# A recommendation tower: another order of gram fills, copies and moves, and the gram of two tiles with one sample a product

### What is the reference?

```python
e = stack([tbl_f[ids[:, f]] for f in range(26)], axis=1)          # 512 x 26 x 128
combined = concatenate([dense[:, None, :], e], axis=1)            # 512 x 27 x 128
interactions = einsum('bfd,bgd->bfg', combined, combined)         # the gram of each sample
z = concatenate([dense, interactions[:, iu, ju]], axis=1)         # upper triangle: 351 pairs
h = concatenate([z, dense], axis=1)                               # 607
h = maximum(h @ W_top1 + b_top1, 0)                               # 512
h = maximum(h @ W_top2 + b_top2, 0)                               # 256
y = h @ W_top3                                                    # 1
```

### What does the change do?

- The gram of tiles 0 and 1 is made with one sample a product: 27 stationary and 27 moving columns, four samples side by side in the four column quarters of the array. A fill then has 32 products where it had 16. Tiles 2 and 3 keep two samples a product. The copies out of PSUM for tiles 0 and 1 read and write in another order, with the same number of elements.
- TensorE's order: fills and transposes stand in pairs, with four one-hot chunks between; one chunk of layer 1 comes between the last transposes of tile 2 and its first fill; layer 1 of tile 2 comes ahead of the fills of tile 3, which stand in one run.
- VectorE takes one evacuation and one copy of picked rows that ScalarE had, among its one-hots.
- The moves of tile 2 are issued on two queues, five by SyncE and three by ScalarE.

The diff (left out are the new semaphore and calls of the new wait helpers):

```diff
@@ -15,6 +15,7 @@
 PITCH = 32
 FILLS = 4
 RUN = P // QUADS // FILLS
+TILES_BY_SAMPLE = 2
 T_PER_BANK = 4
 T_BANKS = 2
 WARM_UP = 10
...
@@ -228,14 +230,30 @@
         out_written = sem("out_written")
 
         N_WEIGHT_DMAS = 4
-        ACT_EVACUATIONS = 2 * NQ
+        EVACUATED_BY_DVE = [NQ + 1] + list(range(2 * NQ, TILES * NQ))
+        COPIED_BY_DVE = A_PASSES - 2
 
         def wait_evacuated(engine, m):
 
-            if m >= ACT_EVACUATIONS:
-                engine.wait_ge(evacuated_dve, m - ACT_EVACUATIONS + 1)
+            by_dve = sum(d <= m for d in EVACUATED_BY_DVE)
+            if m in EVACUATED_BY_DVE:
+                engine.wait_ge(evacuated_dve, by_dve)
             elif m >= 0:
-                engine.wait_ge(evacuated_act, m + 1)
+                engine.wait_ge(evacuated_act, m + 1 - by_dve)
+
+        def wait_all_evacuated(engine, t):
+
+            by_dve = sum(d < NQ * (t + 1) for d in EVACUATED_BY_DVE)
+            if by_dve > 0:
+                engine.wait_ge(evacuated_dve, by_dve)
+            engine.wait_ge(evacuated_act, NQ * (t + 1) - by_dve)
+
+        def wait_picked_copied(engine, n):
+
+            if n > COPIED_BY_DVE:
+                engine.wait_ge(picked_copied_dve, 1)
+                n -= 1
+            engine.wait_ge(picked_copied, n)
 
         def quartet(q):
             return range(T_PER_BANK * q, min(T_PER_BANK * (q + 1), NG))
@@ -251,6 +269,10 @@
 
         def gram_copy(t, k, j):
 
+            if t < TILES_BY_SAMPLE:
+                first = RUN * (QUADS * k + j)
+                return (gram[QUAD * t:QUAD * t + NF, :, first:first + RUN],
+                        gram_ps[k % 2][QUAD * j:QUAD * j + NF, 0:RUN * NF].rearrange("f (r g) -> f g r", g=NF))
             half, b = divmod(j, 2)
             source = gram_ps[k % 2][QUAD * j:QUAD * j + NF, 0:RUN * 2 * NF].rearrange("f (r b g) -> f b g r", b=2, g=NF)
             first = 2 * RUN * (2 * k + half)
@@ -308,7 +330,7 @@
 
                 sp.wait_ge(gram_copied_act, FILLS * (t + 1))
                 sp.wait_ge(gram_copied_dve, FILLS * (t + 1))
-                for b in (1, 4, 2, 3, 0, 5, 6, 7) if t < LAST else (1, 4, 0):
+                for b in ((1, 4, 2, 3, 0, 5, 6, 7), (1, 4, 2, 3, 0, 5, 6, 7), (1, 4, 0, 5, 6), (1, 4, 0))[t]:
                     move_block(sp, t, b)
             sp.wait_ge(y_copied, 2)
             sp.dma_start(out, y_row).then_inc(out_written, 16)
...
@@ -404,14 +426,22 @@
             def gram_fill(t, k):
                 if k == 0:
 
-                    wait_evacuated(pe, NQ * (t + 1) - 1)
-                    pe.wait_ge(picked_copied, A_PASSES if t < TILES // 2 else PASSES)
+                    wait_all_evacuated(pe, t)
+                    wait_picked_copied(pe, A_PASSES if t < TILES // 2 else PASSES)
                     pe.wait_ge(dense_copied, 1)
                     pe.wait_ge(gaps_cleared, 1)
                 if FILLS * t + k >= 2:
 
                     pe.wait_ge(gram_copied_act, FILLS * t + k - 1)
                     pe.wait_ge(gram_copied_dve, FILLS * t + k - 1)
+                if t < TILES_BY_SAMPLE:
+                    for r in range(RUN):
+                        for j in range(QUADS):
+                            sample = feat[:, t * P + RUN * (QUADS * k + j) + r, 0:NF]
+                            last = nc.tensor.matmul(gram_ps[k % 2][QUAD * j:QUAD * j + NF, r * NF:(r + 1) * NF], sample, sample,
+                                                    start=True, stop=True, tile_position=(0, QUAD * j))
+                    last.then_inc(gram_done, 1)
+                    return
                 for r in range(RUN):
                     for half in range(2):
                         first = t * P + 2 * RUN * (2 * k + half) + 2 * r
...
@@ -493,15 +523,15 @@
             pick_first()
             pick(1)
             pick(2)
+            pick(3)
             transpose_quartet(0, 0)
-            pick(3)
             transpose_quartet(0, 1)
             pick(4)
             transpose_quartet(0, 2)
             transpose_quartet(0, 3)
             pick(5)
+            pick(6)
             transpose_quartet(1, 0)
-            pick(6)
             transpose_quartet(1, 1)
             pick(7)
 
@@ -510,37 +540,32 @@
             pick_next(8, 0)
             pick_next(8, 1)
             transpose_quartet(1, 2)
+            transpose_quartet(1, 3)
             pick_next(8, 2)
+            pick_next(8, 3)
             gram_fill(0, 0)
-            pick_next(8, 3)
-            pick_next(8, 4)
             gram_fill(0, 1)
-            transpose_quartet(1, 3)
-            pick_next(8, 5)
-            pick_next(8, 6)
+            for c in range(4, 8):
+                pick_next(8, c)
             gram_fill(0, 2)
-            pick_next(8, 7)
+            gram_fill(0, 3)
             pick_begin(9)
-            pick_next(9, 0)
-            gram_fill(0, 3)
-            pick_next(9, 1)
-            pick_next(9, 2)
+            for c in range(0, 4):
+                pick_next(9, c)
             gram_fill(1, 0)
+            gram_fill(1, 1)
             transpose_quartet(2, 0)
-            pick_next(9, 3)
-            pick_next(9, 4)
-            gram_fill(1, 1)
-            pick_next(9, 5)
-            pick_next(9, 6)
+            for c in range(4, 8):
+                pick_next(9, c)
             gram_fill(1, 2)
+            gram_fill(1, 3)
             transpose_quartet(2, 1)
-            pick_next(9, 7)
-            gram_fill(1, 3)
             layer1_dense_of_first_two()
             transpose_quartet(2, 2)
-            for c in range(KC):
-                layer1_pairs(0, c)
+            layer1_pairs(0, 0)
+            layer1_pairs(0, 1)
             transpose_quartet(2, 3)
+            layer1_pairs(0, 2)
             gram_fill(2, 0)
             gram_fill(2, 1)
             layer2(0)
@@ -553,15 +578,14 @@
             layer2(1)
             layer1_dense(2)
             transpose_quartet(3, 2)
+            layer1_pairs(2, 0)
+            layer1_pairs(2, 1)
             transpose_quartet(3, 3)
-
-
-            gram_fill(3, 0)
-            gram_fill(3, 1)
-            for c in range(KC):
-                layer1_pairs(2, c)
-            gram_fill(3, 2)
-            gram_fill(3, 3)
+            layer1_pairs(2, 2)
+
+
+            for k in range(FILLS):
+                gram_fill(3, k)
             layer2(2)
             layer1_dense(LAST)
             layer3(0)
@@ -623,6 +647,13 @@
             def evacuate(t, q):
                 dve.wait_ge(transposed, NQ * t + q + 1)
                 dve.tensor_copy(*evacuation(t, q)).then_inc(evacuated_dve, 1)
+
+            def copy_picked(p):
+                g, samples = passes[p]
+                n, first, width = len(groups[g]), FIRST_PICK + groups[g][0], samples.stop - samples.start
+                dve.wait_ge(picked, p + 1)
+                dve.tensor_copy(feat[:, samples, first:first + n],
+                                picked_ps[p % 2][:, 0:n, 0:width].rearrange("d a s -> d s a")).then_inc(picked_copied_dve, 1)
 
             def copy_gram(t, k):
 
@@ -658,26 +689,29 @@
                     make_pass_of_one(p)
                 else:
                     make_pass_of_two(p)
-            make_onehots(8)
-            make_onehots(9, 0, 2)
+            make_onehots(8, 0, 2)
+            evacuate(1, 1)
+            make_onehots(8, 2, 5)
+            copy_picked(COPIED_BY_DVE)
+            make_onehots(8, 5)
+            make_onehots(9, 0, 3)
             copy_gram(0, 0)
-            make_onehots(9, 2, 4)
             copy_gram(0, 1)
-            make_onehots(9, 4, 6)
+            make_onehots(9, 3, 6)
             copy_gram(0, 2)
+            copy_gram(0, 3)
             make_onehots(9, 6)
-            copy_gram(0, 3)
             copy_gram(1, 0)
+            copy_gram(1, 1)
             evacuate(2, 0)
-            copy_gram(1, 1)
-            copy_gram(1, 2)
-            evacuate(2, 1)
             dve.wait_ge(weights_loaded, 16 * N_WEIGHT_DMAS)
             dve.tensor_tensor(w_dense_sb[:, 0, :], w_dense_sb[:, 0, :], w_dense_sb[:, 1, :], ALU.add).then_inc(weights_summed, 1)
+            copy_gram(1, 2)
             copy_gram(1, 3)
+            evacuate(2, 1)
             evacuate(2, 2)
+            evacuate(2, 3)
             relu1(0)
-            evacuate(2, 3)
             copy_gram(2, 0)
             copy_gram(2, 1)
             relu2(0, range(N2))
@@ -689,11 +723,9 @@
             relu2(1, range(N2))
             evacuate(3, 2)
             evacuate(3, 3)
-            copy_gram(3, 0)
-            copy_gram(3, 1)
             relu1(2)
-            copy_gram(3, 2)
-            copy_gram(3, 3)
+            for k in range(FILLS):
+                copy_gram(3, k)
             relu2(2, range(N2))
             relu1(LAST)
             relu2(LAST, [1])
@@ -794,12 +826,12 @@
             make_onehot(3)
             act.wait_ge(dense_loaded, 16)
             nc.scalar.copy(feat[:, :, DENSE], dense_sb[:]).then_inc(dense_copied, 1)
-            evacuate(0, 0)
```

(29 more changed lines are left out.)

### What does the profiler show before the change?

The page is one execution under the profiler, slowest core; times in us unless marked ns, Lnnn a source line. Parts: engine busy times, 40 slices in busy tenths (PEclk is TensorE's granted clock), DMA queues, the critical chain, the costliest instruction groups (busy, mean ns, idle before and its releaser), DMA issues.

```text
span 107.7 us, 2648 instructions
## 1 busy us (share of the span) xinstructions
PE 100.4 (93%) x1048; PEld 88.4 (82%) x1048; DVE 73.1 (68%) x153; ACT 56.2 (52%) x98; POOL 67.0 (62%) x67
## 2 busy tenths in 40 slices
PE   3999999799999999999999999896999969999992
PEld 3986767578878779989999998796999959997970
DVE  4599999999799999999765453623554555252111
ACT  5396989990899919986447423302422204240131
POOL 3477888778777777889777777777677500006000
PEclk9999999999999999999999999999999999999999
DMA  2999999999822899710121233133122310001100
GB/s 58 293 350 370 407 390 385 403 350 345 294 62 52 285 348 387 239 30 0 49 55 49 65 91 93 46 86 91 51 55 67 94 37 6 0 6 43 30 0 1
DMA packets 7950, 16.33 MB, mean 152 GB/s; under 512 B 1933, under 2 KB 3969, under 8 KB 7938
## 3 DMA queue, kind: packets, MB, share of 16 engines
q1 hardware_dynamic: 5755, 12.15, 32.0%
q0 software_dynamic: 1888, 3.69, 12.2%
q10 hardware_dynamic: 295, 0.33, 1.3%
HBM read 15.37 MB, written 0.00 MB: 143 GB/s over the span
## 4 chain that ended last, share of the span: by engine, by line
PE 84%; DVE 8%; issue 2%; DMA 2%; SPq 1%; POOL 1%; ACT 1%; DVEq 0%; POOLq 0%
PE picked_ps L351 40%; PE gram_ps L419 16%; PE picked_ps L458 9%; PE picked_ps L475 5%; PE transposed_ps L401 5%; PE gram_ps L492 4%; DVE onehot_dve L586 3%; DVE table_lo L591 3%; DMA wanted_sb<-tables_sb 2%; PE picked_ps L432 2%; PE gram_ps L458 1%; DVE feat L625 1%; PE transposed_ps L487 1%; PE picked_ps L444 1%; SPq L264 1%
## 5 line engine op out<-in xcount | busy, mean ns | idle before, releaser
L333 POOL DMA_INDIRECT rows<-tbl,ids_sb x56 | 64.3, 1148 | 19.5 <-issue 16.8
L351 PE MATMUL picked_ps<-onehot_dve,table_hi 128*128 128x512 f32 (+1 forms) x114 | 37.3, 352 | 1.2 <-DVE table_lo L591 0.9
L351 PE MATMUL picked_ps<-onehot_dve,table_lo 128*128 128x512 f32 (+1 forms) x114 | 35.5, 338 | 0.0
L586 DVE TENSOR_SCALAR onehot_dve<-wanted_sb,row_small 128x512 fp32r<-128x512 int32 (+1 forms) x63 | 32.0, 555 | 1.8 <-DMA wanted_sb<-pick_ids 1.1
L351 PEld LDWEIGHTS picked_ps<-onehot_dve,table_hi 128*128 128x128 f32 x114 | 21.6, 190 | 5.4 <-issue 1.9
L351 PEld LDWEIGHTS picked_ps<-onehot_dve,table_lo 128*128 128x128 f32 x114 | 21.4, 188 | 2.4 <-DVE table_lo L591 0.3
L757 ACT COPY tables_sb<-gram_ps 27x216 f32<-27x216 f32 x32 | 10.8, 338 | 21.4 <-PE gram_ps L419 19.0
L631 DVE COPY tables_sb<-gram_ps 27x216 f32<-27x216 f32 x32 | 12.3, 383 | 10.9 <-PE gram_ps L419 9.0
L419 PE MATMUL gram_ps<-feat 128*64 128x54 f32 x512 | 17.5, 224 | 1.7 <-DVE feat L625 1.7
L419 PEld LDWEIGHTS gram_ps<-feat 128*64 128x64 f32 x512 | 15.9, 138 | 3.5 <-DVE feat L625 2.2
L591 DVE TENSOR_TENSOR table_lo<-tables_sb,table_hi 128x512 fp32r<-128x512 f32 (+1 forms) x24 | 16.7, 694 | 0.0
(11 more groups left out here) (43 smaller groups left out, 70.7 us busy)
## 6 DMA issues: line engine op xcount, KB each, us to landing
tables_sb<-pick_tables SPq DMA_DIRECT2D x10, 512.0 KB, 5.6
wanted_sb<-pick_ids SPq DMA_DIRECT2D x4, 512.0 KB, 5.9
rows<-tbl,ids_sb POOLq DMA_INDIRECT x56, 4.8
wanted_sb<-pick_ids SPq DMA_DIRECT2D x3, 256.0 KB, 5.8
w_pairs_sb<-w_pairs SPq DMA_DIRECT2D x1, 768.0 KB, 8.4
tables_sb<-pick_tables SPq DMA_DIRECT2D x1, 640.0 KB, 8.4
tables_sb<-pick_tables SPq DMA_DIRECT2D x2, 256.0 KB, 4.1
w_dense_sb<-w_dense SPq DMA_DIRECT2D x1, 512.0 KB, 6.4
```

The costliest lines, as they stand in the source:

```text
L333: pool.indirect_dma_start(rows[t % (TILES - 1)][:, f, :], None, tables[f], bass.IndirectOffsetOnAxis(ap=ids_sb[:, t * NG + f:t * NG + f + ...
L351: last = nc.tensor.matmul(picked_ps[p % 2][:, a, 0:width], part[g % 2][:, a * n + c, :], onehot[:, a, 0:width], start=c == 0 and part is t ...
L586: dve.tensor_scalar(onehot_dve[m % DVE_RING][:, 0:n, 0:width], wanted[i][:, 0:n, samples], row_numbers(g)[:, c:c + 1], None, ALU.is_equal) ...
```

### How long did it take before?

| what | value |
|---|---|
| time, median of 3 runs | 109.4 us (109.33 to 109.85) |
| time of the profiled execution | 109.51 us |
| its span | 107.7 us |
| TensorE matmul busy | 100.4 us (93%), 1048 records |
| VectorE busy | 73.1 us (68%) |
| ScalarE busy | 56.2 us (52%) |
| GpSimd busy | 67.0 us (62%) |
| chain that ended last, share of TensorE | 84% |
| granted TensorE clock | 1.0 of full speed throughout |

### Did it help?

New time over old: 1.0063, so slower.

| what | before | after |
|---|---|---|
| median of 20 runs | 109.18 us | 110.72 us |
| range of the runs | 108.71 to 109.85 us | 108.91 to 112.67 us |
| ratio, runs near the fastest (below the table) | 1 | 1.0063, 95% interval 1.0039 to 1.0087 |
| profiled execution | 109.51 us | 108.91 us |
| its span | 107.7 us | 107.1 us |

At full clock alone the runs after have a median of 110.17 us, 0.9% above before. The profiled execution of after is the shortest of its 20 runs, so its trace shows where time went and came from, and the sizes have to be taken from the runs.

A forecast was written before the change was run, and what follows sets the result against it. The prediction took TensorE as the limit where the change acts. From 109.4 us it took 2.55 us for the order and added 4.3 us for the quarters: 111.2 us, range 106.7 to 114.8.

The forecast's parts named there:

- savings of order: TensorE's new order: fewer changes between fills and other work, and hidden evacuation waits; together about 2.55 us less.
- the price of the quarters: Fills of tiles 0 and 1 by sample: estimated 1.6 us each, eight times 0.54 us, 4.3 us more.
- the lower bound: A new fill of tiles 0 and 1: if time went with columns, about 16 ns a record, staying at 1.07 us.
- the gram's copies: Copies of the gram: they keep their element count and stay off the path.
- the moves' issue: Tile 2's moves: 0.85 us an issue, 2.17 us landing; eight in a row would hold back the earlier layer 1.
- TensorE was the limit: First fill to first dense layer: no wait worth naming, so TensorE's gains or losses in tiles 0 and 1 reach the end.
- The 1.7 us of waits for the last evacuations of tiles 2 and 3: TensorE ahead of the fills of tiles 2 and 3: a chunk of layer 1 should hide nearly all 1.7 us.
- changes between fills and other work: TensorE's order: each change priced at about 0.17 us; five fewer give about 0.85 us.
- doubled fills: Fills of tiles 0 and 1: if time went with instructions, a fill would double, making the kernel about 115 us.

### Why was the prediction right or wrong?

The prediction was 111.2 us, 106.7 to 114.8: savings of order of 2.55 us, and 4.3 us more for the gram by sample. The direction came out, the size did not (0.6% slower, 0.9% among the runs at full clock, instead of 1.6%), and the reason given for it was wrong.

**Main cause.** The reordering saves about 3 us, and two waits that it brings with it eat that up. With VectorE's copy of the picked rows of pass 6 put back on ScalarE, the changed kernel went from 1.0063 to 0.9861 of the time before, 2.2 us less; with ScalarE's relu put ahead of its moves as well, it went to 0.9733 (106.5 us beside 110.0 us). Of the last 1.4 us the wait itself explains 1.04. With both waits in it, it is 0.6% slower than before. No run had the new order without both the waits and the quarters, so the 3 us include what the quarters cost or give.

**The step that failed first: the price of the quarters.** The prediction put a fill by sample between 1.07 us (time goes with columns) and twice that (time goes with instructions), estimated 1.6 us, and added 8 x 0.54 = 4.3 us. Measured: between nothing and about 0.7 us. With two samples a product put back in all tiles, the changed kernel kept its ratio of 1.0063 (at full clock alone it went from 1.009 to 1.003); with the quarters alone in the old order, the kernel before took 1.0001 of its time (0.9963 to 1.0038). The term was mis-sized because the lower bound was none, and because 1.6 us was taken for all eight fills. Tile 0's go faster than that bound: 128 records in 1.48 us are 11.6 ns each, under the 16 ns that half of the 32.5 ns of an old record would give. Tile 1's lie between the bounds, at 17 to 25 ns (2.16 to 3.2 us a pair, against the 3.2 us of two estimated fills), with gaps that nothing in the trace explains, and give back what tile 0 gains. The sum of the four pairs was 7.4, 8.3, 8.9 and 9.1 us in four traces, where two samples a product take 8.0 us in four equal pieces of 2.01 us. The Trainium skill, page "TensorEngine Tiling (Array Packing)", section "Instruction Overhead", says that each matmul has about 60 cycles of overhead, so that one of few columns costs as much as one of 60; an estimate from that page is 25 ns a record at 2.4 GHz, 1.6 us a fill. Tile 0's 11.6 ns a record in four column quarters are less than half of that; the measurement decides.

**The step that was missing: VectorE's new work ahead of pass 8.** The prediction costed the gram's copies, found their elements unchanged and off the path, and passed over the copy of picked rows that moves to VectorE. TensorE may begin pass 8 only when pass 6 has left its PSUM buffer. On ScalarE, with it put back, that copy is done at 46.9 us, 2.3 us before TensorE begins pass 8, and ScalarE still stands idle for 1.3 us behind it. On VectorE it stands behind an evacuation and one-hots of pass 8, and VectorE was the late engine just there: after its last one-hot of pass 7 the chain runs through two one-hots, an evacuation, three more one-hots and the copy of 0.95 us, and TensorE stands 2.15 us. The page before showed VectorE's one-hots and low parts of the tables on the chain; that was the warning.

**The second missing step: what the second queue costs its engine.** The prediction counted the moves' issue as 0.85 us each and gave three of them to ScalarE, but did not ask what else ScalarE had to do meanwhile. Its relu of tile 1 waited behind 3.2 us of issuing, and TensorE 1.04 us for it. With the relu put ahead in the kernel that had its copy back on ScalarE, no move came late, and the kernel took 1.4 us less.

**What held.** TensorE was the limit, so what it was spared counted. The 1.7 us of waits for the last evacuations of tiles 2 and 3 vanished as forecast. The order saved more than was counted: with two samples a product, the stretch from the start of pass 8 to the first dense layer took 17.84 us, where before it took 19.35 us (49.06 to 68.41), 1.5 us less for four fewer changes between fills and other work and one gap of 0.4 us; four times 0.17 us, 0.7 us, had been counted for it. With the two waits out, the kernel is 2.7% faster than before (0.9733, 0.9664 to 0.9802), 2.9 us by that ratio, against the 2.55 us forecast for the order alone.

**Why the size came out smaller.** A cost of 4.3 us of which at most some 0.7 us is there and two waits of about 3.2 us that were not seen nearly cancel; the range held the plain median of 110.7 us by that luck. The range also stopped short of its own worst case: with doubled fills the sum is 109.4 - 2.55 + 8 x 1.07 = 115.4 us.

### What carries over to other kernels?

When work is moved to another engine, look in the trace at that engine in the very stretch, not at its share of the span: VectorE was busy 68% of the span, but late just where it got one copy more, and an instruction behind which another engine waits for a buffer goes ahead of work that runs in advance. Issuing a DMA takes the engine's own time (here three moves 3.2 us), so put ahead of it whatever the next product waits for. A gain of a part measured in one trace (7.4 us instead of 8.0 us of fills) has to be seen in several before it is believed.

### What did the runs show of the hardware?

**Short products came fast, but in bursts.** With 27 stationary and 27 moving columns in four column quarters, a pair of fills of tile 0 took 1.46 to 1.76 us in four traces, 11.4 to 13.8 ns a record. By the start times in these traces, records of one burst begin 7 to 12 ns apart, and between bursts lie holes: 0.2 to 0.5 us in a pair of tile 0, 0.7 to 1.9 us in a pair of tile 1 (the steps of over 60 ns from one start to the next, added up), with the granted clock at 1.0. At the worst, with the quarters alone in the old order, handfuls came about 0.7 us apart. It is not the number of short products before them: with tile 0 on two samples a product, tile 1's pairs still took 2.91 and 2.79 us. Products of 64 by 54 columns in the same stretch showed no gap (2.01 us a pair). The cause was not shown. In the kernel with the copy put back, tile 0's moves were issued from 58.3 us on, beside tile 1's fills; but a gap of 0.26 us stood in tile 0's fills at 56.1 us, ahead of the first move, and with the quarters alone the last fill of tile 1 ran at full pace (0.7 us) beside the moves. The queue that brings instructions moved 10 packets of 16 KB in the trace of the changed kernel and 8 with two samples a product in all tiles; whether TensorE ran out of instructions was not tried.

**A wait of 2.2 us could cost more than itself.** Behind it the granted clock fell to the lower of its two levels, 1.2 GHz, for about 3.4 us in the trace of the kernel with the relu put ahead: two chunks of pass 8 took 2.08 us there instead of 1.20, and six transposes 1.26 us instead of 0.66, together 1.5 us more. The mean clock of a run fell below 0.99 in 7 of 20, 5 of 10 and 3 of 4 runs of the three kernels that have the wait, and in none of the 18 runs of the three that have the copy put back. In the changed kernel such runs took 112.1 us in the median, the others 110.2 us. It also fell in 1 of 10 runs of the kernel before with the quarters alone, which has no such wait; that run left no trace, so where it fell is not known.
